# Two attention stages with 64-wide heads: another place for the projections in each period, and another spread over the periods

**Profiler page.** The page is one execution under the profiler, slowest core; times in us unless marked ns, Lnnn a source line. Parts: engine busy times, 40 slices in busy tenths (PEclk is TensorE's granted clock), DMA queues, the critical chain, the costliest instruction groups (busy, mean ns, idle before and its releaser), DMA issues. The chain is left out here.

```text
span 3571.4 us, 60043 instructions
## 1 busy us (share of the span) xinstructions
PE 2892.8 (81%) x20602; PEld 2079.4 (58%) x20664; DVE 1956.5 (55%) x5928; ACT 1428.6 (40%) x3306; POOL 456.2 (13%) x415
## 2 busy tenths in 40 slices
PE   6999897696789998984777879836998897789875
PEld 4776565695566665653545656525776565555542
DVE  2555555203245455558886755654223664888984
ACT  4666443021265564541114535511221233555523
POOL 0000211000000002000001011130010201543520
PEclk9999998555899999996889989968999997899985
DMA  2000100131200000001001000000010000000000
GB/s 93 1 0 1 68 18 1 71 118 71 102 1 1 0 1 27 1 0 37 0 0 41 0 9 1 0 32 1 30 47 1 22 0 10 3 6 6 3 1 24
DMA packets 25813, 75.69 MB, mean 21 GB/s; under 512 B 10923, under 2 KB 12210, under 8 KB 20918
## 3 DMA queue, kind: packets, MB, share of 16 engines
q1 hardware_dynamic: 25654, 73.67, 5.7%
HBM read 71.57 MB, written 2.10 MB: 21 GB/s over the span
## 5 line engine op out<-in xcount | busy, mean ns | idle before, releaser
L2540 DVE SCALAR_TENSOR_TENSOR x_res<-l2f_ps_y,l2f_by_e,x_res 128x256 f32<-128x256 f32 x128 | 55.9, 478 | 234.1 <-PE l2f_ps_y L2396 234.1
L2661 POOL TENSOR_TENSOR l3x_e<-l3x_e,l3x_low 128x512 f32<-128x512 f32 x96 | 161.1, 1713 | 139.9 <-DVEq L2850 139.9
L1287 DVE CUSTOM_DVE_ANT_0 l1a_s_sb<-l1a_ps_s,causal 128x128 f32<-128x128 f32 (+1 forms) x256 | 76.3, 353 | 146.9 <-PE l1a_ps_s L1139 146.8
L2729 PE MATMUL l3x_ps_o<-l3x_e,l3x_v 128*32 128x256 f32 x512 | 99.4, 431 | 53.4 <-DVE l3x_e L2823 53.3
L2823 DVE TENSOR_TENSOR l3x_e<-l3x_e,l3x_share 128x512 f32<-128x512 f32 x128 | 140.3, 1152 | 0.8
L2846 DVE TENSOR_TENSOR arena<-l3x_e,arena 128x1024 f32<-128x1024 f32 x96 | 120.2, 1252 | 35.2 <-ACT l3x_e L2786 25.3
L1277 DVE TENSOR_TENSOR l0a_s_sb<-l0a_s_sb,causal 128x512 f32<-128x512 f32 x64 | 44.7, 698 | 153.9 <-ACT l0a_s_sb L1217 153.9
L2714 PE MATMUL l3x_ps_s<-l3x_qt,l3x_kt 128*128 128x256 f32 x512 | 122.3, 400 | 5.4 <-ACT l3x_v L2769 5.4
L819 DVE CUSTOM_DVE_ANT_0 l0x_masked<-l0x_pair,l0x_table 128x256 f32<-128x256 f32 x256 | 90.8, 420 | 60.5 <-PE l0x_pair L539 59.9
L819 DVE CUSTOM_DVE_ANT_0 l1x_masked<-l1x_pair,l1x_table 128x256 f32<-128x256 f32 x256 | 90.7, 420 | 59.0 <-PE l1x_pair L539 58.7
L1231 ACT ACTIVATE l1a_p_sb<-l1a_s_sb,l1a_row_min 128x128 f32<-128x128 f32 (+1 forms) x256 | 112.5, 444 | 2.6 <-DVE l1a_row_min L1287 2.4
(11 more groups left out here) (728 smaller groups left out, 7280.4 us busy)
## 6 DMA issues: line engine op xcount, KB each, us to landing
l0f_w<-in_l0f_w_first SPq DMA_DIRECT2D x16, 1024.0 KB, 6.6
l0f_w<-in_l0f_w_second SPq DMA_DIRECT2D x8, 1024.0 KB, 5.8
l2f_wd<-in_l2f_wd SPq DMA_DIRECT2D x8, 768.0 KB
arena<-in_l0f_w_slot SPq DMA_DIRECT2D x2, 2048.0 KB, 7.8
arena<-in_l2f_wu SPq DMA_DIRECT2D x4, 682.0 KB
arena<-in_l2a_rpb SPq DMA_DIRECT2D x1, 2144.0 KB
l2a_rpb_t<-in_l2a_rpb_t SPq DMA_DIRECT2D x1, 2144.0 KB, 9.2
x_res<-in_x_tiles SPq DMA_DIRECT2D x1, 2048.0 KB, 7.4
```

Of the source, the lines that this page charges most:

```text
L2661: pool.tensor_tensor(at, at, low[:, :, :], ALU.subtract).then_inc(sub_done, 1)
L2729: mm = pe.matmul(out[j * SL:(j + 1) * SL, 0, :], v[par][:, k, h, :], e[par][:, h, k, :], start=False, stop=k == QT - 1, skip_group_check=True)
```

**Timings so far.**

| what | before |
|---|---|
| median time of 3 runs | 3580.05 us (3578.66 to 3581.05) |
| profiled execution | 3573.14 us, span 3571.4 us |
| PE busy over the span | 81% |
| DVE busy, ACT busy over the span | 55%, 40% |
| PE busy in 100 to 150 us (`l0a`) | 47.92 of 50 us, granted clock 0.97 |
| PE busy in 1100 to 1150 us (`l1a`) | 46.00 of 50 us, granted clock 0.97 |
| ACT busy in 100 to 150 us, in 1100 to 1150 us | 34.99 us, 29.50 us |

**Reference program.**

```python
# l0a: 4 key/value heads, soft cap, causal
q, k, v = x @ Wq.T, x @ Wk.T, x @ Wv.T          # heads of 64; k, v repeated 4 times
s = 30 * tanh(q @ k.T / 8 / 30)                 # causal mask
y = (softmax(s) @ v) @ Wo.T
...
# l1a: keys and values through a latent of 128, causal
lat = x @ w_kv_down
k, v = split(lat @ w_kv_up)                     # 16 heads of 64 each
s = (x @ w_q) @ k.T / 8                         # causal mask
y = (softmax(s) @ v) @ w_out
```

**Patch.** The table of tasks is spread differently over the periods, the tasks stand between scores and values on PE, and ACT takes the exponentials and the tasks ahead of the values' result and the transposed probabilities. DVE normalises ahead of its copy of the transposed probabilities. What is left over of the first projections is run in two halves, in the first two periods.

```diff
         if self.low_rank:
-            order = [("xt", 0), ("lat", 0), ("k0", 0), ("k1", 1), ("k2", 1), ("k3", 1), ("q0", 2), ("v0", 2), ("y0", 3), ("y1", 4),
-                     ("q1", 5), ("v1", 5), ("q2", 6), ("v2", 6), ("q3", 7), ("v3", 7)]
+            order = [("xt", 0), ("lat", 1), ("q0", 1), ("k0", 2), ("k1", 2), ("q1", 2), ("y0", 3), ("y1", 4),
+                     ("k2", 5), ("v0", 5), ("q2", 5), ("k3", 6), ("v1", 6), ("v2", 6), ("q3", 7), ("v3", 7)]
+            needed = "k0"
         else:
-            order = [("xt", 0), ("k0", 0), ("q0", 1), ("v0", 2), ("y0", 3), ("y1", 4), ("q1", 5), ("q2", 6), ("q3", 7)]
+            order = [("xt", 0), ("k0", 1), ("q0", 2), ("y0", 3), ("v0", 3), ("y1", 4), ("q1", 5), ("q2", 6), ("q3", 7)]
+            needed = "q0"
...
-        self.late = [n for n in ("q1", "v1", "q2", "v2", "q3", "v3") if n in self.period]
+        names = [n for n in self.tasks.names if n[0] != "y"]
+        self.late = names[names.index(needed) + 1:]
...
-            return [n for n in tasks.names if a.period[n] == t and (before if n[0] == "y" else after)]
-
-        def first_batch(b, t):
-
-            return isinstance(b, int) and b == 0 and t == 0
+            periods = (t,)
+            if isinstance(b, int) and b == 0 and t < 2:
+                periods = (0, 1) if t == 1 else ()
+            return [n for n in tasks.names if a.period[n] in periods and (before if n[0] == "y" else after)]
+
+        def held_over(b, t):
+
+            half = len(a.late) // 2
+            return (a.late[:half], a.late[half:])[t] if isinstance(b, int) and b == 0 and t < 2 else []
...
             def scores(b, par, t):
                 if t % 2 == 0:
-                    have(b - 1, f"q{t // 2}")
+                    needed = [n for n in tasks.names if n in (f"q{t // 2}", f"k{t // 2}")][-1]
+                    have(b - 1, needed)
...
             # PE, batch
                     if not over(b):
                         scores(b, par, t)
-                    if first_batch(b, t):
-                        for n in a.late:
-                            run_task(-1, 1, n, False, True)
+                    for n in held_over(b, t):
+                        run_task(-1, 1, n, False, True)
+                    for n in due(b, t, before, after):
+                        run_task(b, par, n, before, after)
                     values(b, par, t)
                     turn(b, par, t)
-                    for n in due(b, t, before, after):
-                        run_task(b, par, n, before, after)
...
             # ACT, batch
-                    if first_batch(b, t):
-                        for n in a.late:
-                            take(-1, 1, n)
+                    for n in held_over(b, t):
+                        take(-1, 1, n)
                     if a.softcap and not over(b):
                         cap(b, t)
-                    take_out(b, par, t)
-                    take_turned(b, par, t)
                     if not over(b):
                         exps(b, t)
                     for n in due(b, t, False, after):
                         take(b, par, n)
+                    take_out(b, par, t)
+                    take_turned(b, par, t)
...
             # DVE, batch
                         hide(b, t) if a.softcap else find_min(b, t)
+                    normalise(b, par, t)
                     take_turned(b, par, t)
-                    normalise(b, par, t)
```

**Estimate beforehand.** It took PE to set the pace in both stages, with only its idle time to win. l1a +27 us, l0a -5 us and the last batch 2 us sum to +24 us: 3604 us, 8 times in 10 between 3580 and 3622.

**After the run.** The kernel now needs 1.6% more time.

| what | before | after |
|---|---|---|
| median time | 3579.43 us (3578.66 to 3581.05) | 3635.24 us (3633.45 to 3644.26) |
| ratio, 95% interval | | 1.016 (1.0143 to 1.0178) |
| first scores of `l0a` to first scores of the stage behind it | 342.7 us | 354.4 us |
| first scores of `l1a` to first scores of the stage behind it | 394.2 us | 455.5 us |
| one batch in the loop of `l0a`, of `l1a` (mean of four) | 41.1 us, 48.1 us | 40.3 us, 55.0 us |

The change costs 56 us. The lower rows of the table come from the two profiled executions (starts of the first scores; starts of POOL's copies of the next batch). The one of after is the longest of its four and that of before is shorter than its median, so that they lie 71 us apart and the shares come out somewhat large.

A forecast was written before the change was run, and what follows sets the result against it.

The forecast's parts named there:

- the third task of a period: In l1a, PE stands about 2.1 us for the first task's PSUM buffer, in three periods a batch.
- 1.0 us left of that for `xt`: In l0a and l1a, about 1.0 us a batch of PE's wait for xt stays.
- the 27 us forecast: In l1a, PE waits 7.3 us a batch instead of 3.5: +3.8 us, over seven batches +27 us.
- strongest way to the other side: ACT copies the first task before PE reaches the third: some 17 us won, about 3563 us; faster by over 0.2%: 0.10.
- The last batch: Without projections, ACT copies transposed probabilities after the exponentials, lengthening the loop to the next values: put at 2 us.
- the terms of the prediction (0.7 us won): In l0a, 1.1 us won less some 0.4 us for y1, over seven batches -5 us.
- `y1` waiting on the add of `y0`: In l0a, a wait that takes some 0.4 us off the 1.1 us won.

**Why the prediction was right on the waits and wrong in the time.**

**What was right.** It forecast a slowdown, and named the main cause: the third task of a period reuses the buffer of the first, ACT empties it only behind the exponentials, and PE, with only the scores and two tasks ahead of it, stands still. It forecast 2.1 us for such a wait and 1.0 us left of that for `xt`; measured were 2.04 us, and 1.1 us (`l1a`) and 1.0 us (`l0a`). Over the whole of `l1a`, PE's waits for task buffers, `xt`, `lat` and the row minima grew from 30.1 to 56.5 us, by 26 us, beside the 27 us forecast; two small ones that it hadn't counted nearly cancel (`lat`, 3.4 us, gone; the scores waiting for the row minima, 3.0 us more). That the third task's wait, with what follows it, is the main cause of the measured outcome was shown by one edit: with the copy of the first of three tasks moved ahead of the exponentials in `l1a`, and nothing else, the kernel took 3576.3 us beside 3576.5 us for the kernel before. A loss as large as the whole 56 us was gone, all of it in `l1a`, which came out 9 us shorter than in the kernel before, while `l0a` kept the 12 us that it had lost.

**What was wrong.** The sum was +24 us, the measurement +56 us. The prediction counted what PE waits, and took PE's own work as the same in either order, without a reason. That step failed in two ways, the first two below; the third is a term that was too small. The same step shows in the prediction's strongest way to the other side: with the waits for the buffer gone it had 3563 us, 17 us less than before, and the run with the early copy, where they are gone, won nothing.

- *The clock behind a wait.* A wait was counted with its length alone. In this kernel PE ran slow for some microseconds behind 8 of 16 waits of 2 us: the values took up to 1.49 us from start to start there, 0.81 us otherwise, and the granted clock over 50 us of `l1a` fell to 0.90 to 0.97. With 16 extra transposes put into each wait the buffer came free no sooner, but none of 17 such waits had a slow stretch behind it, and 13 us of the 56 were gone. The clock is at either 1.2 or 2.4 GHz; 1.49 against 0.81 us is near that factor of two. The kernel before had its own slow stretches behind its waits (granted clock 0.93 to 0.97 in `l1a`), so that the net cost is smaller than the 2.7 us a batch that filling the waits gave back.
- *The neighbours on PE.* Scores, values and transposes have three tile shapes (64\*128, 128\*64, 128\*128), and tasks have that of the transposes. Where the shape changes, the next weight load stands idle for 0.17 to 0.33 us; where a task follows the transposes there is no gap. The old order has three changes in a period, the new one four, and a period of one `q` task grew from 4.20 to 4.40 us. Over two stages of 64 periods that is up to 128 x 0.2 = 25 us. Two runs bear it out: in the kernel with the early copy, transposes straight behind the tasks and ahead of the values won 19 us (3558.0 us); in the kernel with the new table and the old order, values put between transposes and tasks lost 31 us (3578.8 us), of which some 9 us are waits for DVE. The Trainium skill, in "TensorEngine Tiling (Array Packing)", section Key Properties, says that a change of the tiling mode drains TensorE; the trace agrees, with its gaps of 0.17 to 0.33 us at each change of shape and none between two pieces of 128\*128.
- *The last batch.* Without projections to do, PE there waits for ACT's copies of the transposed probabilities, which now stand behind the exponentials. The prediction put that at 2 us, a figure that no row stood behind. These are the waits of `l1a` in the kernel before from 1290 us to the end of the stage, and in the kernel after from 1340 us:

```profile
PE l1a_ps_o L1157 <- ACT l1a_pt L1241: 2.2, 3, 0.7
```

```profile
PE l1a_ps_o L1165 <- ACT l1a_pt L1248: 7.0, 7, 2.1
```

They grew by 4.8 us in `l1a`, and in `l0a` from 2.1 to 8.3 us: 11 us instead of 2.

With these the sum can be made again, roughly: 24 us of the prediction, 25 us for the neighbours, 9 us more in the last batches, and some 10 us for the clock in `l1a`, whose batches grew by 6.9 us (3.8 us of waits, 1.6 us of shape changes, 1.5 us left for the clock, times seven). Against it stands `l0a`: with the shorter wait its granted clock, 0.95 to 1.00 before, is 1.00 in each stretch of 50 us from 100 to 300 us, and its batch fell by 0.8 us, where the terms of the prediction (0.7 us won) and the shape changes (1.6 us lost) would give a rise of 0.9 us; 1.7 us times seven are 12 us. Part of that is the 0.4 us a batch that the prediction took off for `y1` waiting on the add of `y0`: no such wait shows from 100 to 300 us. The terms come to 56 us, beside 56 measured, and that they meet so well is partly luck: they were read from two profiled executions that lie 71 us apart, and the 10 and the 12 us are what was left over. The waits, the neighbours and the clock in `l1a` were each tested by a run; what is put down to `l0a`'s clock was only worked out.

**What the words of the change hide.** It has two parts with opposite signs. The new table of tasks with the old order inside a period took 3547.2 us, 29 us less than before (ratio 0.991, 0.9878 to 0.9942), since `xt` is now copied one period ahead of its first user. The new order inside a period costs 85 us on top of that; in the traces, where it is 94 us, 70 of them lie in `l1a`.

**What to carry to other kernels.**

When work is moved between two others, count for each shared buffer how much of other work still lies between filling it and needing it again, and where its emptying stands in the other engine's order; three tasks over two buffers need that emptying inside the period, and the cure may be one copy moved, not the tasks. Count the changes of tile shape on TensorE along the new order, and put pieces of one shape side by side. And price an idle microsecond of a busy TensorE above one microsecond where the rows behind such waits show a lower clock.

**What the runs showed of the hardware that wasn't expected.**

- Behind 8 of 16 waits of 1.9 to 2.3 us in an otherwise busy PE came stretches at a lower granted clock (0.90 to 0.97 over 50 us in `l1a`), and behind the other 8, four of the five longest among them, none; what decides between the two stays open. With work put into the waits none of 17 had one. With the table new and the order old, the third tasks waited 1.1 us three times a batch, and the granted clock was 1.00 in each stretch of 50 us from 1050 to 1300 us.
- A change of tile shape cost PE 0.15 to 0.20 us in these stages, and it is visible as idle time of the weight load, 0.33 us behind pieces that end with 256 columns and 0.17 us behind those that end with 128.
